# A build-time planner in place of hand-written slots: attention and a routed expert layer on 16 images

## The edit

- **Order.** The slot tables go. `lay_out` lists every step with its engine, an assumed length, what it comes after, and for PSUM users what frees the bank. `arrange` gives each step an urgency (the longest chain of lengths from it to the end; block takes get 500 more), then plays the engines forward: whenever one is free it takes the most urgent step that is ready. Each engine's code is then emitted in that order, and the same play deals out the PSUM banks. The semaphores decide when things run.
- **Roots.** `pair_of_roots(j)` treats the input norm of image j+1 and the second norm of image j-1 together; the size root of image n (`root_of_size`) goes alone. The number of chains per image stays two. `qkv` of image n now needs `stats2` of image n-2 and no longer the `square` steps of image n-1; `logits` and `xf` of image n need `stats1` of image n+2.
- **Rings.** Three in place of two for `x_tok`, `xf_tok`, the plan and the DRAM table `rows_in`; two in place of one for `qkv` and `gate_f`; roots in a ring of three.
- **PSUM.** `y_ps` has two banks, `t_ps` is gone, and block transposes share the four banks of `ab` with attention.
- **Small.** One more small input DMA on ACT's queue; 21 in place of 14 zeroing DMAs at the start; weight loads of blocks are a step of their own on SP. Paths for unrouted ("dense") images exist, but `DENSE` is empty.

```diff
-PERIOD = 42
-PACE = tuple((0.6, 0.6, 0.6, 0.8)[n] if n < 4 else 1.0 for n in range(BATCH))
-PE_SLOT = {"X0": 0.25, "X1": 2, "Q0": 15.25, "Q1": 16.1, "Q2": 16.45, "Q3": 17.55, "Q4": 18.65, "Q5": 20.25, "Q6": 20.85,
...
+IN_BUFS, OUT_BUFS, PLAN_RING = 3, 3, 3
+X1_RING, XF_RING, BACK_RING, YG_RING, OUT_RING = 8, 3, 3, 16, 4
+X_RING, TOK_RING, QKV_RING, PAIR_RING = 2, 3, 2, 3
+BANKS, Y_BUFS = 4, 2
...
+        step("DVE", a("root_s"), 2.2, [a("square2")] + chain("norm2"), 0.05)
...
+            step("POOL", of("send", n, t), 2.49, [a("place"), a("xf1")] + before + ([("turn", BLOCK0[p - IN_BUFS + 1] - 1)] if p >= IN_BUFS else []), 3.0)
...
+            step("POOL", of("fetch", n, t), 2.49, before + [("table", p)], 3.4)
...
+        for j in range(-1, BATCH + 1):
+            ready = ([("stats1", j + 1)] if j + 1 < BATCH else []) + ([("stats2", j - 1)] if j > 0 else [])
...
+            step("DVE", of("pair", j), 2.0, ready, 0.05)
...
+    for name in reversed(order):
+        _, length, more, _, _, _, _ = steps[name]
+        urgent[name] = length + more + max((urgent[f] for f in follow[name]), default=0.0)
+    urgency = {name: urgent[name] + favour(name) for name in steps}
...
+            open_banks = [b for b in range(BANKS) if held[b] is None or all(ended.get(x, 1e9) <= now for x in held[b])]
+            found = [name for name in ready[e] if ready_at[name] <= now and (steps[name][4] is None or open_banks)]
...
+            name = max(found, key=lambda x: (urgency[x], str(x)))
+            _, length, more, _, bank, done, kind = steps[name]
+            if kind in ("exp", "gelu") and kind != table:
+                length, table = length + 1.3, kind
...
+def favour(name):
+
+    if name[0] == "take":
+        return 500.0
+    return 0.0
...
-        t_ps = ctx.enter_context(nc.psum_tensor("t_ps", [P, HALF], F32))
-        y_ps = ctx.enter_context(nc.psum_tensor("y_ps", [P, HALF], F32))
+        y_ps = ctx.enter_context(nc.psum_tensor("y_ps", [P, Y_BUFS, HALF], F32))
...
+            def pair_of_roots(j):
+
+                k = slice(0 if j + 1 < BATCH else 1, 2 if j > 0 else 1)
+                v, base = spread[:, j % PAIR_RING, k, :], ROOT * (j + 1)
+                if j + 1 < BATCH:
+                    dve.wait_ge(s_st1, (j + 2) * ST1)
+                if j > 0:
+                    dve.wait_ge(s_st2, j * ST2)
+                wait(dve, s_pair, base)
+                guess(v, root_y[:, k, :], root_t[:, 0, k, :], s_pair, base)
...
+            def root_of_size(n):
+
+                dve.wait_ge(s_ss, (n + 1) * TILES)
...
+                guess(power[:, :], size_y[:, :], size_t[:, 0, :], s_size, SIZE * n + 1)
...
-                wait(pe, s_yb, q)
+                wait(pe, s_yb, b - Y_BUFS + 1)
```

More of the change, by code:

```diff
@@ L54 @@
[L54 to L61, removed]
@@ L519, in _ @@
+            pool.wait_ge(s_const, POOL_CONSTS)
+            for what, n, t in in_order("POOL"):
+                if what == "send":
+                    send(n, t)
+                if what == "fetch":
+                    fetch(n, t)
         @block.scalar
@@ L580, in weigh @@
+                for h in [h for h in range(2) if what == f"cw_t{h}"]:
+                    i = DENSE.index(n)
+                    act.wait_ge(s_w_mm, i * 2 + h + 1)
+                    if i > 0 and h == 0:
+                        act.wait_ge(s_join, JOIN_OF[DENSE[i - 1], 1] + 1)
+                    act.activation(cw_t[:, h * HALF:(h + 1) * HALF], bank(n, f"W{h}")[0:EXPERTS, :], ACT.Copy).then_inc(s_cw_t, 1)
             def weigh(n, t):
-                k = n * TILES + t
+                k = sent_before(n) * TILES + t
@@ L655, in over_dims, with r1, r2, attention @@
                 return per_head(k).unsqueeze(3).broadcast_to((P, TILES, HEADS, HEAD_DIM))
-            q_heads = qkv[:, :, Q_COL:K_COL].rearrange("p t (h d) -> p t h d", d=HEAD_DIM)
-            def attention(n, g):
-                for h in [h for h in range(2) if n > 0 and g == at(n, DVE_SLOT[f"bn1_{h}"])]:
+            def r1(n):
+                return root[:, (n - 1) % PAIR_RING, 0, :]
+            def r2(n):
+                return root[:, (n + 1) % PAIR_RING, 1, :]
+            def attention(what, n):
+                mine = qkv[:, n % QKV_RING, :, :]
+                q_heads = mine[:, :, Q_COL:K_COL].rearrange("p t (h d) -> p t h d", d=HEAD_DIM)
+                k = mine[:, :, K_COL:V_COL]
+                x1 = x1_tok[:, n % X1_RING, :, :]
+                for h in [h for h in range(2) if what == f"bn1_{h}"]:
@@ L743, in attention @@
+                for h in [h for h in range(2) if what == f"bn2_{h}"]:
                     if h == 0:
                         dve.wait_ge(s_x1, n + 1)
-                        wait(dve, s_r2, n * ROOT)
+                        wait(dve, s_st2, n * ST2)
                     for t in range(h * HT, (h + 1) * HT):
@@ L782, in attention @@
                     choose(n)
-                if g == at(n, DVE_SLOT["place"]):
+                if what == "place":
                     find_rows(n)
-                if g == at(n, DVE_SLOT["table"]) and n + 1 in FIRST + (BATCH,):
-                    make_plan(group_of(n))
             def input_stats(n, h):
```

1100 lines of the change are left out of this document (693 added, 407 removed).

## The program it belongs to

```python
# x: (16, 128, 32, 32): 16 images of 128 channels and 1024 positions (tokens)
x = x + attention(layernorm_over_channels(x))
t = tokens(x)                                   # (16, 1024, 128)
t = t + experts(layernorm_over_channels(t))
# attention: xn = rmsnorm(x, g_norm); q, k, v = W_qkv @ xn (4 heads of 32)
#   q = softmax over the 32 dims of a head; k = softmax over the 1024 positions
#   context = k @ v^T per head; out = rmsnorm(W_out @ (context^T q) + b_out, g_out)
# experts: probs = softmax(t @ gate_w + gate_b) over 8 experts, top 2 kept
#   y = sum over the 2 experts of prob * (gelu(t @ W1[e] + b1[e]) @ W2[e] + b2[e])   # hidden 256
```

## Where the time went without the edit

| | |
|---|---|
| median of 3 runs | 835.83 us (833.05 to 839.36) |
| span of the profiled execution | 835.2 us |
| busy: PE, PE weight loads, DVE, ACT, POOL | 637.4, 527.6, 589.4, 518.1, 517.3 us |
| DMA | 173.45 MB, mean 208 GB/s |

### Profiler output for the unedited kernel

The page is one execution under the profiler, slowest core; times in us unless marked ns, Lnnn a source line. Parts: engine busy times, 40 slices in busy tenths (PEclk is TensorE's granted clock), DMA queues, the critical chain, the costliest instruction groups (busy, mean ns, idle before and its releaser), DMA issues. The chain is left out here.

```text
span 835.2 us, 15573 instructions
## 1 busy us (share of the span) xinstructions
PE 637.4 (76%) x3979; PEld 527.6 (63%) x3979; DVE 589.4 (71%) x2185; ACT 518.1 (62%) x1382; POOL 517.3 (62%) x536
## 2 busy tenths in 40 slices
PE   4647536889898989798989898889888787788411
PEld 2525415777877787677778777677767676677300
DVE  4688997877889888888898888887888652122211
ACT  2434325666769596868696868686867573576432
POOL 1004464352277777777777777777777777776274
PEclk9778777999999999999999999999999997899855
DMA  7400035757687988797878787888787888799322
GB/s 176 138 25 31 24 123 159 222 171 241 206 235 220 288 250 263 202 283 237 254 229 281 236 260 220 276 243 246 219 270 229 261 255 256 233 269 315 125 66 69
DMA packets 120864, 173.45 MB, mean 208 GB/s; under 512 B 20792, under 2 KB 82888, under 8 KB 120776
## 3 DMA queue, kind: packets, MB, share of 16 engines
q1 hardware_dynamic: 103352, 138.65, 54.5%
q0 software_dynamic: 16384, 33.59, 13.4%
q10 hardware_dynamic: 1040, 0.21, 0.1%
HBM read 112.86 MB, written 62.14 MB: 210 GB/s over the span
## 5 line engine op out<-in xcount | busy, mean ns | idle before, releaser
L490 POOL DMA_INDIRECT rows_in<-xf_tok,row_of x256 | 258.6, 1010 | 214.8 <-DVE row_of L944 138.3
L504 POOL DMA_INDIRECT y_rows<-rows_out,row_back x256 | 256.3, 1001 | 92.9 <-issue 77.2
L1134 PE MATMUL y_ps<-wb,hid 128*128 128x128 f32 x1472 | 202.2, 281 | 48.1 <-DVE yb L999 42.0
L1134 PEld LDWEIGHTS y_ps<-wb,hid 128*128 128x128 f32 x1472 | 187.2, 194 | 73.7 <-ACT hid L599 45.0
L599 ACT ACTIVATE hid<-h_ps,wb 128x256 f32<-128x256 f32 x368 | 160.9, 475 | 66.6 <-PE h_ps L1124 63.5
L1124 PE MATMUL h_ps<-xt,wb 128*128 128x256 f32 x736 | 195.2, 389 | 0.0
L999 DVE TENSOR_TENSOR yb<-y_ps,wb 128x256 f32<-128x256 f32 x184 | 76.8, 418 | 107.6 <-PE y_ps L1134 105.4
L1124 PEld LDWEIGHTS h_ps<-xt,wb 128*128 128x128 f32 x736 | 131.2, 196 | 17.2
L586 ACT ACTIVATE y_rows<-y_rows,share 128x128 f32<-128x128 f32 x256 | 89.5, 405 | 53.5 <-DMA y_rows<-rows_out,row_back 53.2
L1057 PE MATMUL ab<-wqkv_t,x_sb 128*128 128x392 f32 x256 | 105.6, 532 | 16.5 <-DVE gate_f L733 16.0
L544 ACT ACTIVATE qkv<-ab,root 128x392 f32<-128x392 f32 x128 | 75.3, 588 | 67.0 <-PE ab L1057 46.6
(11 more groups left out here) (174 smaller groups left out, 885.6 us busy)
## 6 DMA issues: line engine op xcount, KB each, us to landing
wb<-experts SPq DMA_DIRECT2D x184, 321.0 KB
xb<-rows_in SPq DMA_DIRECT2D x184, 128.0 KB
rows_out<-yb SPq DMA_DIRECT2D x184, 128.0 KB
rows_in<-zeros SPq DMA_DIRECT2D x78, 128.0 KB, 2.2
x_sb<-in_x_dram SPq DMA_DIRECT2D x16, 512.0 KB, 4.8
out_dram<-out_sb SPq DMA_DIRECT2D x32, 256.0 KB, 3.6
rows_in<-xf_tok,row_of POOLq DMA_INDIRECT x256
y_rows<-rows_out,row_back POOLq DMA_INDIRECT x256, 4.1
```

The lines of the kernel that those rows point to most:

```text
L490: pool.indirect_dma_start(out=rows_in[group_of(n) % 2], out_offset=bass.IndirectOffsetOnAxis(ap=row_of[:, n % X1_RING, k, t:t + 1], axis=0 ...
L504: pool.indirect_dma_start(out=y_rows[:, r, k, :], out_offset=None, in_=rows_out[p % OUT_BUFS][0:BLOCKS[p] * ROWS, :], in_offset=bass.Indir ...
L1134: last = pe.matmul(y_ps[:, i * P:(i + 1) * P], hid[:, q % 2, k, i * P:(i + 1) * P], wb[:, r, HIDDEN + k * CH:HIDDEN + (k + 1) * CH], start ...
```

## Timing with the edit

Change in run time: -1.6%.

The changed kernel takes 825.3 us (821.2 to 826.0, 4 runs) against 836.4 us of before beside it: ratio 0.984, 95% interval [0.981, 0.988]. A second series gave 824.7 us and 0.987 [0.983, 0.991]. It is faster by 1.3 to 1.6%. The forecast was 815.8 with a range of 805 to 826, so the measured time lies at its upper edge.

What follows compares the result with a forecast made beforehand. POOL's issuing of 416 DMAs was taken as the bound: 207 start for good + 546.8 DMAs + 2 middle waits + 10 tail wait + 49.4 end = 815.2 us of span, plus 0.6 around it, 815.8; range 805 to 826, 8-in-10 range 796 to 838.

Steps and rivals of the forecast that it cites:

- S = 207: Head: POOL starts work that no longer stops near 207 us, before 223.93; a gain of 17, bounds 194 and 219.
- S by image 4: Head: image 4 is placed at 208 us if half of DVE's 31 us of fillable waits are filled; 193 if all.
- S by the blocks: Head: group 0's blocks start transposing near 123 us and take about 85, giving 208 and a store.
- Middle waits 2: Middle: new waits of POOL, as the new order has no cushion; 2 us, bounds 0 and 30.
- Tail 10: Tail: POOL waits some 10 us for the last stored block, ahead of image 14's fetch; bounds 3 and 20.
- Around the span 0.6: Outside POOL's span: 0.6 us added to the 815.2 us of span to give the kernel time of 815.8.
- Rings: Buffers: a third rows_in is worth 0 to 1 us; the other rings let the planner run ahead, counted in the head.
- Pairing: Head: cuts the tie by which image 1's `qkv` waited for image 0's outputs, where PE stood idle 3.96 us.
- rival D: ACT: all 34 extra table loads delay what POOL waits for, 43.6 us, giving 859; chance 0.03.
- Rival A: Head fills up: POOL's start for good at 194, tail wait 4, no new wait, giving 795 us; chance 0.15.
- Rival B: Head: the plan isn't what runs; POOL's start for good at 219, tail 15, giving 831 us; chance 0.14.
- Rival C: Middle: POOL waits 3.5 us at each of 12 sends for `row_of`, losing 42 us, giving 856; chance 0.13.

Runs made afterwards that it cites:

- the tie: Planned kernel with the old pairing's tie put back: Q of image n planned after, and waiting for, the size root of image n-1; 861.6 us, ratio 1.030.
- the rank: Planned kernel whose planner takes, among ready steps, the one ready first instead of the one with the longest chain; 863.3 us, ratio 1.033.
- nearer lengths: Kernel with the first six weight loads directly behind their row loads, plus four planner lengths set nearer to the trace; 849.1 us, ratio 1.015.

## Review

### Why the prediction was right, and where it was not

- **What bounds.** Right: the 416 DMAs took 546.0 us (546.8 said), the end 49.2 (49.4), and ten variants lie between 543 and 550, all but the one that makes POOL dearer.
- **S = 207** is the term that was mis-sized: 214.9, and 213.3 in the second profile. The first send (64 said, 63.3 and 61.8) and image 1's (93.5 said, 94.6 and 92.2) came as said. So of the gain of 17 in S the 6 us ahead of the first send were there, and of the 11 behind it only 2.
- **S by image 4.** Its `row_of` was read as half filled, 208; it came at 214.0. DVE's waits fell from 39.0 to 29.5 us, by 9.5 in place of 15.5. Apart from the opening's first load, the largest wait left is close ahead of S (it ends at 191.3), where DVE waits for image 4's squares:

```profile
DVE power L1162 <- ACT square L845: 5.6, 1, 5.6
```

- **S by the blocks.** They took less than I said (77 us from first transpose to last take in place of 85), but started at 126.5 in place of 123, so the last take ended at 203.9 and not at 208. Then "208 and a store" put the store at nearly nothing. It is 11.0 us, since on SP the last six stores stand behind the next group's loads; I had listed SP's queue only for the start. So 3.5 and 11.0 us too late stand against 7.5 too early, and that S isn't further off is luck.
- **The sum of S itself** didn't follow from its two ways: with 5.3 us of fetches ahead of its sends, image 4 at 208 allows S = 203, and the blocks ask for 208 and a store, so they were not both near 207. As it came, the two ways end at 208.9 and 214.9. An order of SP with the stores of group 0 first could thus move S by up to 6 us, an estimate from these rows; it wasn't tried.
- **Middle waits 2**: 2.4. **Tail 10**: 10.9, and by its way: 69.7 us from the last send's end to the release (68.5 said), of which the 46 fetches cover 58.8 (58.9 said). **Around the span 0.6**: the profiled execution took 825.1 us for a span of 823.4, so it is 1.7, and 1.9 to the median. The 0.6 had compared the span of one execution with the median of three runs. 7.9 of S, 0.3 of the middle and the end, and 1.3 around make the 9.5 us between 815.8 and 825.3.
- **Rings** were mis-sized by cause. For the sends' rings "0 to 1" is what was measured, but "the other rings let the planner run ahead and are in S" hides the largest thing here: without them 59 us are lost, 36 of them in the middle's waits.
- **Pairing**: right that it cuts a tie, wrong that its worth is in the head; the tie costs 28 to 32 us outside S. The first send, whose 6 us I had put down to filled waits, is as early with the tie or the old rings in place (59.4 and 62.7); of what was undone only the rank moved it, to 80.2. PE's granted clock up to the first send also rose, from 0.80 to 0.92, so how much of the 7 us is filled waits and how much is clock stays open.
- **Two banks**: nothing to the middle, as said; PE's wait for takes fell, and POOL had none before.
- **Table loads**: ACT 555.9 us, 561.7 said, 64 loads as counted, 1283 ns each, and 1.1 us of idle time ahead of all but the first. Hidden in the middle where planned. The rival D's mechanism is real for loads that aren't in the plan, at half its price (23.1 us for 36 loads, 0.64 each against the 1.28 of D).
- **Rival A** didn't come: in the last 44 us ahead of S PE is busy 42.0, with little left to fill, but from 94 to 131 us it is busy 20.1 of 37 at a clock of 0.77 and DVE 32.3, so the head as a whole isn't full. **Rival B** (S = 219, tail 15) has the sign of the miss in S, which came between its 219 and my 207; its mechanism, lengths that don't hold at the head, got no support, since nearer lengths didn't mend S. They aren't a full test of it, as the four were changed at once. **Rival C**, POOL waits for `row_of` ahead of sends, didn't come in the change, but the rank undone (23.5 us of waits) and the other lengths (17.9) turned into it. The tie and the old attention rings cost POOL's waits (36 to 38 us) at another place, nearly all ahead of the first fetch of a group.

Why so large a change gains so little: POOL was already free of waits in the middle before, and no part of the change touches POOL's DMAs. The pairing (36 us), the attention rings (59) and the rank (38) are each needed within the new order, only to bring the planner's tight order to where the hand-written one with its cushions already was. The gain is the opening up to the first send (7.0 us), the tail's wait (4.3) and 2.0 us between the first send and S, less 1.6 us in the middle.

### What to carry to other kernels

When one engine's issuing fixes the middle, write the span as start, count times spacing, waits and tail, and judge each edit by which of the terms it can touch. An in-order queue that only moves data belongs in that account too: follow the last result through its store, behind whatever the order puts ahead of it. A planned order is a whole: undo one buffer, move one transfer or correct some of its lengths, and the price can show on another engine tens of us later. And before a gain in the head is believed, compare the first event that the edit can't have touched.

### What the runs showed of the hardware beyond that

- A tiny POOL instruction between two indirect DMAs is half free: 0.24 us of iotas added 0.12 us per pair, as the gap ahead of the next DMA shrank from 0.30 to 0.17.
- In seven executions with the same opening on PE, ACT and DVE the first send varied from 59.3 to 63.3 us, and went with PE's granted clock from 30 to 50 us (0.91 with the early ones, 0.83 with the late ones). A difference of 4 us in S between two profiles says little alone.
